# A graph network on one Trainium2 core: the output bias is added to x2 by GpSimd during the qkv projection, not by TensorE in the last layer

## The chip, the cores and the metric

The kernel runs on one core of a Trainium2 chip. A core has five engines that run side by side and meet at semaphores: TensorE (PE; its weight loads are shown as PEld), VectorE (DVE), ScalarE (ACT), GpSimd (POOL) and SyncE (SP), which here only issues DMAs. The metric is the device time of one execution in microseconds, the median of several runs; lower is better.

## What is computed

A graph of 50000 nodes with 256 features and 75000 directed edges (25000 drawn ones and a loop at every node) goes through a block of three graph attention layers and then a layer of dot product attention; each block is added to its input.

```python
h = jnp.maximum(_layernorm(x, axis=-1), 0.0)
x = x + _L0_gnn_ref(h, src, dst, ...)          # three graph attention layers; the sum is x2 of the kernel
h = jnp.maximum(_layernorm(x, axis=-1), 0.0)
x = x + _L1_gnn_ref(h, src, dst, Wq, bq, Wk, bk, Wv, bv, Wo, bo)
# _L1_gnn_ref:
q = (h @ Wq.T + bq).reshape(N, HEAD_DIM, HEADS) * scaling      # k and v alike
s = jnp.einsum('edh,edh->eh', q[row], k[col])                  # softmax over the edges of a node: attn
out = jax.ops.segment_sum(attn[:, None, :] * v[col], row, num_segments=N)
return out.reshape(N, -1) @ Wo.T + bo
```

The last step is thus x2 + mean @ Wo.T + bo for every node; the change moves the place where bo comes in.

## The kernel before

The nodes lie in 392 tiles of 128 rows (a row is a node, 256 float32), handled in 56 batches of BATCH = 7 tiles. The program runs in stages, one behind the other: `sort_and_project` (orders the edges, first projection), two `gat_layer`, `last_gat_layer`, which writes x2 to a DRAM table, then `load_qkv` and `project` (layer norm, ReLU, and the products that give the tables q_table and kv_table), and last `dot_layer`, the attention, which writes the result. Each stage has a program for every engine, in which the order is written out by hand; a loop turn holds four batches, and the last four batches stand behind the loop.

`project` with tag qkv (from L1663). SP loads the rows of x2 into `xin`, four slots of a batch each, four batches ahead (`load`, in which `load_nodes` issues two DMAs, L839 and L840), and stores the batch that is done (`store`: L1716 waits for DVE, L1718 issues one DMA to q_table and one to kv_table). DVE takes a tile's statistics two batches ahead (`statistics`, L1751), and behind the seventh tile of a batch the aggregates (L1758) and the variances (L1760) of that batch. ACT takes the square root of these (`root`, L1824), which stands in its order behind the last tile of a batch, and makes the normalized rows (`relu`, L1832), three tiles ahead, and copies the transposed ones (L1742). PE transposes a tile (`turn_hidden`, L1877) and multiplies it with the weights (`multiply`, L1887, two products for q and k with v, each with two buffers in PSUM). DVE adds the bias as it moves the products to `rows` (`take`, L1778, twice a tile), multiplies q and k of the node itself (`multiply_own`, L1784, both inputs in SBUF) and sums that by head (`sum_own`, L1789). POOL has no program in this stage.

`dot_layer` (from L1911). SP loads x2 by batches (`load_x`) into `x_rows`, which has two halves, and stores them again when the result stands in them. POOL gathers the rows of the edges' other ends (`gather`, L1956, an indirect DMA a tile). For a tile PE spreads q over the edges (`spread_q`, L2158), adds up the messages (`add_up`, L2166), transposes the mean (`turn_mean`, L2174) and multiplies it with Wo (`multiply`): four instructions L2183, and a fifth, L2184, with three rows of ones and the bias in three bfloat16 parts, which adds bo to the same PSUM bank, p_next. p_next has one buffer. DVE computes the logits, the softmax and the mean (L2037, L2042, L2049, L2057, L2065, and once a batch L931 to L1024), and `finish`, L2074, adds p_next to x_rows. L972 is the first instruction of DVE in a loop turn.

Of the kernel before, what the change touches and what calls it, by code (L numbers as in the profile page):

```python
# [4 lines left out]
F32 = mybir.dt.float32  # L5
# [9 lines left out]
F = 256  # L15
# [159 lines left out]
def sort_and_project(nc, k, src, dst, graphs, x, table):  # L175
# [10 lines left out]
    with ExitStack() as ctx:  # L186
# [57 lines left out]
        ready_there, there, ready_back, back = (s.sem(n) for n in ("ready_there", "there", "ready_back", "back"))  # L244
        compared, rows_found, listed, asked, passed = (s.sem(n) for n in (
            "compared", "rows_found", "listed", "asked", "passed"))
        sorted_, dealt, dealt_turned, dealt_taken, flagged, flags_summed, walled, stored = (s.sem(n) for n in (
            "sorted", "dealt", "dealt_turned", "dealt_taken", "flagged", "flags_summed", "walled", "stored"))
        fetched, fetched_before = k.pool_dma[0], k.pool_count[0]
        block = ctx.enter_context(nc.Block())  # L250
# [46 lines left out]
        def _(pool):  # L297
# [15 lines left out]
            for g, graph in enumerate(graphs):  # L313
                pool.dma_start(graph.edges[0:2 * P, :].rearrange("(p r) c -> p (r c)", r=2), pair[0][:, g, :]).then_inc(listed, 16)
                pool.dma_start(graph.edges[2 * P:2 * P + 2, :], none[0:2, 0:P]).then_inc(listed, 16)
            pool.wait_ge(listed, 64)
            pool.wait_ge(asked, 1)

            pool.sem_inc(passed, 1)
            for g, graph in enumerate(graphs):  # L320
                for i in range(BC):
                    for r in range(2):
# [3 lines left out]
                                                bounds_check=2 * P + 1, oob_is_err=False).then_inc(fetched, 16)  # L326
            k.pool_count[0] += 16 * NG * BC * 2
            pool.wait_ge(walled, 1)
            for g, graph in enumerate(graphs):
                pool.dma_start(graph.walls[0:3 * P, :].rearrange("(i p) c -> p i c", p=P),  # L330
                               both[:, g, 0:3, 0:WALL]).then_inc(stored, 16)
                pool.dma_start(graph.walls[3 * P:NBK, :], both[0:NBK - 3 * P, g, 3, 0:WALL]).then_inc(stored, 16)
            pool.wait_ge(stored, 64)

# [484 lines left out]

def load_qkv(nc, k, w_qkv, b_qkv):  # L820

    with ExitStack() as ctx:
        s = Scope(nc, ctx, "weights_qkv")
        loaded = s.sem("loaded")
        block = ctx.enter_context(nc.Block())

        @block.sync
        def _(sp):
            sp.dma_start(k.w_qkv[:], w_qkv.rearrange("(c p) n -> p c n", p=P)).then_inc(loaded, 16)
            sp.dma_start(k.b_qkv_row[:], b_qkv.rearrange("(o n) -> o n", o=1).to_broadcast([P, 3 * F])).then_inc(loaded, 16)  # L830
            sp.wait_ge(loaded, 32)

# [829 lines left out]

def project(nc, k, tag, x, parts, er=None):  # L1663

# [7 lines left out]
    with ExitStack() as ctx:  # L1672
# [10 lines left out]
        product = [[s.ps(f"product{m}{i}", [P, 512]) for i in range(products)] for m in range(len(parts))]  # L1683
        own = s.sb("own", [P, F])
        (own_product, own_summed, passed, chain, chain_scale, variances, roots, scaled, hid, hid_turned, copied, multiplied, taken) = (
            s.sem(n) for n in (
# [20 lines left out]
        def _(sp):  # L1707
            def load(a, last=False):

                sp.wait_ge(hid, a.i * BATCH)  # L1710
                load_nodes(sp, x, xin[:, a.s], a.i, loaded[a.s], last and not padded)

            def store(a):
# [3 lines left out]
                for m, part in enumerate(parts):  # L1717
                    sp.dma_start(part[0][bass.ds(a.i * (BATCH * P), BATCH * P), :].rearrange("(b p) f -> p b f", p=P),  # L1718
                                 rows[m][:, a.q]).then_inc(stored[a.q], 16)

            for h in range(RP):
                load(batch_of(0, h))
            with sp.Fori(0, turns - 2) as turn:
                for h in range(RP):
                    load(batch_of(turn, h + RP))
                    store(batch_of(turn, h))
            for h in range(2 * RP):
                a = batch_of(turns - 2, h)
                if h < RP:
                    load(a.plus(RP), h == RP - 1)  # L1730
                store(a)
            for q in range(2):
                sp.wait_ge(stored[q], 16 * (NBATCH // 2) * len(parts))

        def copy(eng, a, b):
# [175 lines left out]
def dot_layer(nc, k, graph, q_table, kv_table, x_in, x_out):  # L1911
# [4 lines left out]
    with ExitStack() as ctx:  # L1916
# [230 lines left out]
        def _(pe):  # L2147
# [29 lines left out]
            def multiply(a, b):  # L2177
# [4 lines left out]
                for c in range(2):  # L2182
                    nc.tensor.matmul(p_next[:, 0:F], mean_t[:, ring(a, b), c, :], k.w_o[:, c, :], start=(c == 0), stop=False)  # L2183
                nc.tensor.matmul(p_next[:, 0:F], k.ones_b[0:3, :], k.bias_parts[:],  # L2184
                                 start=False, stop=True).then_inc(product, 1)

# [407 lines left out]
def gnn_kernel(nc, x, src, dst, W, al, ar, b, w_qkv, b_qkv, w_o, b_o, out):  # L2594

    with ExitStack() as ctx:
# [11 lines left out]
        tables = [nc.dram_tensor(f"table{i}", (NP, ROW), F32, kind="Internal").ap() for i in range(2)]  # L2608
        x2 = nc.dram_tensor("x2", (NP, F), F32, kind="Internal").ap()
        er_table = nc.dram_tensor("er_table", (NP, HEADS), F32, kind="Internal").ap()  # L2610
        q_table = nc.dram_tensor("q_table", (NP, QROW), F32, kind="Internal").ap()
# [23 lines left out]
        with ExitStack() as late:  # L2635
            k.w_qkv = late.enter_context(nc.sbuf_tensor("w_qkv", [P, 2, 3 * F], F32))
            k.b_qkv_row = late.enter_context(nc.sbuf_tensor("b_qkv_row", [P, 3 * F], F32))
            load_qkv(nc, k, w_qkv, b_qkv)
            project(nc, k, "qkv", x2, [(q_table, QROW, k.w_qkv[:, :, 0:F], F, k.b_qkv_row[:, 0:F]),
                                       (kv_table, 2 * F, k.w_qkv[:, :, F:3 * F], 2 * F, k.b_qkv_row[:, F:3 * F])])  # L2640
        if_crowded, k.pool_count = k.pool_count, if_fit
        with nc.If(crowded == FITS):
            dot_layer(nc, k, by_src, q_table, kv_table, x2, out)
        k.pool_count = if_crowded
# [33 lines left out]
```

## Time and profile before

| | |
|---|---|
| median of 3 runs | 5464.52 us (5459.02 to 5469.26) |
| profiled execution | 5459.3 us, its span 5457.6 us |
| TensorE, busy | 5041.5 us (92%) |
| VectorE, busy | 4698.7 us (86%) |
| ScalarE, busy | 1975.4 us (36%) |
| GpSimd, busy | 1695.5 us (31%) |
| mean granted TensorE clock | 0.975 |

The span goes from the first to the last instruction of the profiled execution. Busy shares are means over stages that differ, so the stages are read one by one, by windows of the span. The granted clock is a share of 2.4 GHz; its lower level is 0.5, 1.2 GHz. An instruction's mean duration is longer than the step from one start to the next where instructions overlap in an engine's pipeline.

### The profile page before, as it was taken

Reading aid. Unit: us, or ns where it says so; the run is one execution under the profiler, and the core shown is the slowest. Engines: PE = TensorE matmul, PEld = TensorE weight load, DVE = VectorE, ACT = ScalarE, POOL = GpSimd, SP = SyncE. Lnnn points to the kernel's source line nnn. Section 1 sums busy time; section 2 is a strip of 40 time slices with the busy share of each in tenths; the row PEclk is TensorE's granted clock in tenths of the full one; section 3 lists DMA queues with packets and bytes.
Section 4 is the critical chain, followed back from the end, with each engine's and each line's share of the span. In section 5 each row is a group of like instructions: output and inputs, shape, how many; then the busy total and the mean of one; then the engine's idle time right before and its main releaser. Section 6 shows DMA issues by size and latency. Waiting matters only on the chain. (4 is left out here: it accounts for less than half of the span.)

```text
span 5457.6 us, 108793 instructions
## 1 busy us (share of the span) xinstructions
PE 5041.5 (92%) x24194; PEld 3588.1 (66%) x24194; DVE 4698.7 (86%) x14482; ACT 1975.4 (36%) x6836; POOL 1695.5 (31%) x1610
## 2 busy tenths in 40 slices
PE   4999799999899999989999979999999889999999
PEld 3777577777677777756666645555555557666666
DVE  7998699999899999968888867777777679999998
ACT  2565355555455555521111122222222222222222
POOL 0001444444254444445555400000000044344432
PEclk9999799999999999989999989999999989999999
DMA  4666455555445555457777745555555477777775
GB/s 133 208 220 202 128 158 157 158 157 158 134 145 158 157 157 158 154 166 241 241 241 241 226 152 182 172 181 174 178 177 176 157 245 250 247 247 251 251 249 181
DMA packets 927321, 1032.64 MB, mean 189 GB/s; under 512 B 77432, under 2 KB 844320, under 8 KB 927144
## 3 DMA queue, kind: packets, MB, share of 16 engines
q1 hardware_dynamic: 838376, 897.74, 50.7%
q0 software_dynamic: 88768, 133.02, 8.2%
q8 instruction: 52, 0.85, 0.1%
q14 instruction: 125, 1.02, 0.1%
HBM read 743.14 MB, written 418.35 MB: 213 GB/s over the span
## 5 line engine op out<-in xcount | busy, mean ns | idle before, releaser
L1085 POOL DMA_INDIRECT kept_rows<-table,gat_place x784 | 812.7, 1037 | 935.7 <-DVE gat_mean L1167 633.8
L1887 PE MATMUL qkv_product<-w_qkv,qkv_hidden_t 128*128 128x256 f32 (+1 forms) x3136 | 1081.1, 488 | 0.0
L1956 POOL DMA_INDIRECT kept_rows<-kv_table,dot_place x392 | 426.0, 1087 | 1846.7 <-DVE dot_place L2028 1255.0
L1282 PE MATMUL gat_p_next<-kept_w_gat,gat_mean_t 128*128 128x280 f32 x3136 | 881.6, 404 | 0.0
L1887 PEld LDWEIGHTS qkv_product<-w_qkv,qkv_hidden_t 128*128 128x128 f32 x3136 | 565.9, 190 | 232.0 <-issue 188.4
L1282 PEld LDWEIGHTS gat_p_next<-kept_w_gat,gat_mean_t 128*128 128x128 f32 x3136 | 577.8, 190 | 151.1 <-DVE gat_mean_t L1174 41.1
L1778 DVE TENSOR_TENSOR qkv_rows<-qkv_product,b_qkv_row 128x256 f32<-128x256 f32 (+1 forms) x784 | 399.9, 552 | 274.8 <-PE qkv_product L1887 272.0
L1421 POOL DMA_INDIRECT kept_rows<-table,gat_place x392 | 427.2, 1090 | 379.2 <-DVE gat_x_rows L1507 175.0
L1264 PE MATMUL gat_p_sum<-kept_rows,gat_onehot 128*128 128x264 f32 x1568 | 504.7, 404 | 20.0 <-DVE kept_rows L1151 3.1
L1347 ACT COPY gat_out_rows<-gat_p_next 128x264 f32<-128x264 f32 x784 | 296.5, 378 | 606.0 <-PE gat_p_next L1282 606.0
L1338 ACT ACTIVATE gat_mean_t<-gat_p_mean,kept_b_col 128x128 f32<-128x128 f32 x1568 | 494.3, 371 | 52.0 <-PE gat_p_mean L1273 45.5
L696 PE MATMUL order_p_product<-kept_w_gat,order_hidden_t 128*128 128x280 f32 x1568 | 441.1, 405 | 0.6 <-ACT order_hidden_t L654 0.6
L2183 PE MATMUL dot_p_next<-kept_w_o,dot_mean_t 128*128 128x256 f32 x1568 | 411.0, 385 | 14.0 <-DVE dot_x_rows L2074 13.9
L1167 DVE TENSOR_TENSOR gat_mean<-gat_p_sum,kept_rows 128x256 f32<-128x256 f32 x784 | 330.6, 422 | 28.9
L1174 DVE SCALAR_TENSOR_TENSOR gat_mean_t<-gat_mean_t 128x256 f32<-128x256 f32 x784 | 326.7, 417 | 18.8 <-ACT gat_mean_t L1338 3.5
L1590 PE MATMUL gat_p_sum<-kept_rows,gat_onehot 128*128 128x264 f32 x784 | 273.3, 431 | 73.7 <-DVE kept_rows L1493 73.6
L2183 PEld LDWEIGHTS dot_p_next<-kept_w_o,dot_mean_t 128*128 128x128 f32 x1568 | 289.2, 192 | 79.2 <-issue 27.5
L1159 DVE SCALAR_TENSOR_TENSOR kept_rows<-gat_p_sum,kept_rows 128x256 f32<-128x256 f32 x784 | 320.9, 409 | 2.1 <-PE gat_p_sum L1264 2.0
L1151 DVE TENSOR_TENSOR kept_rows<-kept_rows,gat_weight 128x256 f32<-128x256 f32 x784 | 316.7, 405 | 0.0
L1273 PE MATMUL gat_p_mean<-kept_ident,gat_mean 128*128 128x128 f32 x1568 | 310.4, 280 | 1.6 <-ACT gat_mean_t L1338 1.6
L1040 ACT COPY gat_onehot_t<-gat_p_turn 128x512 f32<-128x512 f32 x336 | 178.9, 532 | 357.0 <-PE gat_p_turn L1033 355.1
L1877 PEld LDWEIGHTS qkv_turned<-kept_ident,qkv_hidden 128*128 128x128 f32 x784 | 106.3, 142 | 306.1 <-issue 270.2
(258 smaller groups left out, 9537.6 us busy)
## 6 DMA issues: line engine op xcount, KB each, us to landing
kept_rows<-table SPq DMA_DIRECT2D x168, 896.0 KB, 5.3
table<-gat_out_rows SPq DMA_DIRECT2D x112, 924.0 KB, 4.3
kv_table<-qkv_rows SPq DMA_DIRECT2D x56, 1792.0 KB, 9.4
table<-order_rows_out SPq DMA_DIRECT2D x56, 924.0 KB, 4.3
q_table<-qkv_rows SPq DMA_DIRECT2D x56, 924.0 KB, 4.3
dot_q_rows<-q_table SPq DMA_DIRECT2D x56, 924.0 KB, 9.0
x<-gat_x_rows SPq DMA_DIRECT2D x56, 896.0 KB, 5.0
dot_own_v<-kv_table SPq DMA_DIRECT2D x56, 896.0 KB, 9.8
```

Source lines behind the costliest of these rows:

```text
L696: last = nc.tensor.matmul(p_product[n % 2][:, 0:WCOLS], hidden_t[:, n % RP, c, :], k.w_gat[:, 0, c, :], start=(c == 0), stop=(c == 1))
L1085: pool.indirect_dma_start(rows[:, a.s, b, 0, :], None, table_in, bass.IndirectOffsetOnAxis(place[:, a.s, b:b + 1], 0), bounds_check=N - 1, ...
L1167: dve.tensor_tensor(mean[:, q], p_sum[q][:, 0:F], rows[:, a.s, b, 1, 0:F], ALU.add).then_inc(averaged, 1)
L1174: dve.scalar_tensor_tensor(out=v, in0=v, scalar=SLOPE_ACT, in1=v, op0=ALU.mult, op1=ALU.max).then_inc(activated, 1)
L1264: nc.tensor.matmul(p_sum[q][:, 0:ROW], hot.rows[:, a.s, b, :], rows[:, a.s, b, 0, :], start=True, stop=True).then_inc(summed, 1)
L1282: last = nc.tensor.matmul(p_next[q][:, 0:WCOLS], mean_t[:, ring(a, b), c, :], k.w_gat[:, layer + 1, c, :], start=(c == 0), stop=(c == 1))
L1338: last = nc.scalar.activation(mean_t[:, ring(a, b), c, :], p_mean[:, c * P:(c + 1) * P], ACT.Identity, bias=k.b_col[:, layer, c:c + 1])
L1421: pool.indirect_dma_start(rows[:, a.s, b, 0, :], None, table_in, bass.IndirectOffsetOnAxis(place[:, a.s, b:b + 1], 0), bounds_check=N - 1, ...
L1778: last = dve.tensor_tensor(rows[m][:, a.q, b, 0:cols], product[m][r][:, 0:cols], bias, ALU.add)
L1887: last = nc.tensor.matmul(product[m][out][:, 0:cols], hidden_t[:, r, c, :], w[:, c, :], start=(c == 0), stop=(c == 1))
L1956: pool.indirect_dma_start(rows[:, a.s, b, 0:KV], None, kv_table, bass.IndirectOffsetOnAxis(place[:, a.s, b:b + 1], 0), bounds_check=N - 1, ...
L2183: nc.tensor.matmul(p_next[:, 0:F], mean_t[:, ring(a, b), c, :], k.w_o[:, c, :], start=(c == 0), stop=False)
```

## The change

Three things go together. In `project`, POOL gets a program: for every batch it waits until the rows of x2 are loaded, adds the bias `b_o` to all seven tiles in one instruction, out of the slot of `xin` into one of two halves of a free part of `k.rows`, and SP stores that half to a new DRAM table, x2_more. SP's load of a batch now waits until the add that reads the same slot is done, and the add waits until the half that it writes is stored. In `load_qkv`, the bias is broadcast to all partitions as one more row. In `dot_layer`, x2_more is loaded where x2 was, and the product L2184 goes away. Some semaphores of the first stage are shared with later ones, so that there are enough of them.

```diff
@@ def load_qkv(nc, k, w_qkv, b_qkv, b_o):
             sp.dma_start(k.b_qkv_row[:], b_qkv.rearrange("(o n) -> o n", o=1).to_broadcast([P, 3 * F])).then_inc(loaded, 16)
-            sp.wait_ge(loaded, 32)
+            sp.dma_start(k.b_o_row[:], b_o.rearrange("(o n) -> o n", o=1).to_broadcast([P, F])).then_inc(loaded, 16)
+            sp.wait_ge(loaded, 48)
@@ def project(nc, k, tag, x, parts, more, x_more, er=None):
+        x_rows = k.rows[:, 0:2 * BATCH * F].rearrange("p (q b f) -> p q b f", q=2, b=BATCH)
+        added = s.sem("added")
+        more_stored = [s.sem(f"more_stored{i}") for i in range(2)]
...
             def load(a, last=False):
 
                 sp.wait_ge(hid, a.i * BATCH)
+                sp.sem_inc(passed, 1)
+                sp.wait_ge(added, a.i + 1)
                 load_nodes(sp, x, xin[:, a.s], a.i, loaded[a.s], last and not padded)
...
+            def store_more(a):
+                sp.wait_ge(added, a.i + (RP + 1))
+                sp.dma_start(x_more[bass.ds(a.i * (BATCH * P), BATCH * P), :].rearrange("(b p) f -> p b f", p=P),
+                             x_rows[:, a.q]).then_inc(more_stored[a.q], 16)
+
             for h in range(RP):
                 load(batch_of(0, h))
             with sp.Fori(0, turns - 2) as turn:
                 for h in range(RP):
                     load(batch_of(turn, h + RP))
+                    store_more(batch_of(turn, h))
                     store(batch_of(turn, h))
...
             for q in range(2):
+                sp.wait_ge(more_stored[q], 16 * (NBATCH // 2))
                 sp.wait_ge(stored[q], 16 * (NBATCH // 2) * len(parts))
+
+        @block.gpsimd
+        def _(pool):
+            def add_more(a):
+                pool.wait_ge(loaded[a.s], (a.round + 1) * 32)
+                pool.wait_ge(more_stored[a.q], a.pairs * 16)
+                pool.tensor_tensor(x_rows[:, a.q], xin[:, a.s], more.unsqueeze(1).to_broadcast([P, BATCH, F]),
+                                   ALU.add).then_inc(added, 1)
+
+            pool.sem_inc(added, RP)
+            with pool.Fori(0, turns) as turn:
+                for h in range(RP):
+                    add_more(batch_of(turn, h))
@@ def dot_layer, multiply:
                 for c in range(2):
-                    nc.tensor.matmul(p_next[:, 0:F], mean_t[:, ring(a, b), c, :], k.w_o[:, c, :], start=(c == 0), stop=False)
-                nc.tensor.matmul(p_next[:, 0:F], k.ones_b[0:3, :], k.bias_parts[:],
-                                 start=False, stop=True).then_inc(product, 1)
+                    last = nc.tensor.matmul(p_next[:, 0:F], mean_t[:, ring(a, b), c, :], k.w_o[:, c, :],
+                                            start=(c == 0), stop=(c == 1))
+                last.then_inc(product, 1)
@@ def gnn_kernel
+        x2_more = nc.dram_tensor("x2_more", (NP, F), F32, kind="Internal").ap()
...
-            dot_layer(nc, k, by_src, q_table, kv_table, x2, out)
+            dot_layer(nc, k, by_src, q_table, kv_table, x2_more, out)
```

## Rows read from the trace of the kernel before

**Rows 1.** Windows: us, then PE, PEld, DVE, ACT, POOL busy, clock, DMA share, GB/s.
```profile
3184.00:4354.00 1170.00, 1114.71 (x3917) 660.79 (x3916) 871.19 (x2486) 336.94 (x835) 0.00 (x0) 1.00 0.52 172
...
4420.00:5458.00 1038.00, 999.04 (x4941) 717.06 (x4939) 975.14 (x3053) 268.61 (x919) 396.90 (x364) 0.98 0.72 240
```

**Rows 2.** Timeline of a qkv batch: start us, us, instruction, [idle before and its releaser].
```profile
3709.66 0.17 DVE L1760 TENSOR_SCALAR qkv_rstd<-qkv_mv 128x7 f32<-128x7 f32 x1
...
3709.87 0.21 ACT L1824 ACTIVATE qkv_rstd<-qkv_rstd 128x7 f32<-128x7 f32 x1 [7.80 <-DVE qkv_rstd L1760]
...
3710.38 0.40 SPq L1718 DMA_DIRECT2D q_table<-qkv_rows  x1
...
3710.79 0.43 PE L1877 MATMUL qkv_turned<-kept_ident,qkv_hidden 128*128 128x128 f32 x2 [0.95 <-ACT qkv_hidden L1832]
...
3710.96 0.42 SPq L1718 DMA_DIRECT2D kv_table<-qkv_rows  x1
...
3713.69 1.29 SPq L840 DMA_DIRECT2D qkv_xin<-x  x1
...
3726.18 0.42 DVE L1784 TENSOR_TENSOR qkv_own<-qkv_rows 128x256 f32<-128x256 f32 x1
...
3727.93 1.02 DVE L1778 TENSOR_TENSOR qkv_rows<-qkv_product,b_qkv_row 128x256 f32<-128x256 f32 x2 [0.66 <-PE qkv_product L1887]
...
3728.99 0.42 DVE L1784 TENSOR_TENSOR qkv_own<-qkv_rows 128x256 f32<-128x256 f32 x1
...
3730.50 0.17 DVE L1760 TENSOR_SCALAR qkv_rstd<-qkv_mv 128x7 f32<-128x7 f32 x1
```

**Rows 3.** Waits in the qkv stage, 3184 to 4354: us in total, times, longest.
```profile
PE qkv_turned L1877 <- ACT qkv_hidden L1832: 54.4, 54, 1.3
```

**Rows 4.** Waits in the dot layer, 4420 to 5400.
```profile
DVE dot_with_own L972 <- issue: 36.1, 12, 3.5
...
PE dot_p_sum L2166 <- DVE kept_rows L2049: 16.7, 12, 1.9
...
DVE dot_x_rows L2074 <- PE dot_p_next L2184: 8.8, 8, 1.5
```

**Rows 5.** Timeline of PE around one tile's product in the dot layer.
```profile
4800.76 0.61 PE L2158 MATMUL dot_p_q<-dot_q_rows,dot_onehot_t 128*128 128x264 f32 x2
4801.20 1.03 PE L2183 MATMUL dot_p_next<-kept_w_o,dot_mean_t 128*128 128x256 f32 x4
...
4802.37 0.55 PE L1033 MATMUL dot_p_turn<-kept_ident,dot_onehot 128*128 128x128 f32 x3
```

**Rows 6.** The chain that ended last: start us, us, what; here three turn ends.
```profile
4639.23 2.59 issue
4713.22 2.85 issue
...
4790.24 2.64 issue
```

**Rows 7.** Windows, behind the turn end at 4487; columns as in rows 1.
```profile
4493.00:4500.00 7.00, 6.12 (x17) 4.38 (x18) 5.44 (x19) 0.60 (x3) 3.33 (x4) 0.51 0.86 284
```

**Rows 8.** Waits in the dot layer's last part, 5400 to 5458.
```profile
DVE dot_x_rows L2074 <- PE dot_p_next L2184: 7.8, 14, 1.5
```

**Rows 9.** POOL's groups by line, whole span: busy us, mean ns.
```profile
L309 POOL MEMSET order_window<- 128x3072 f32 x1 | 2.7, 2659 | 0.0
...
L91 POOL TENSOR_SCALAR_AFFINE_SELECT kept_ident<-kept_ones 128x128 f32<-128x128 f32 x1 | 0.3, 286 | 0.1
```

**Rows 10.** DMA issues: count, KB each, median us from issue to landing.
```profile
kv_table<-qkv_rows SPq DMA_DIRECT2D x56, 1792.0 KB, 9.4
...
qkv_xin<-x SPq DMA_DIRECT2D x56, 256.0 KB, 9.1
```

**Rows 11.** The gathers of POOL, 4420 to 5400: duration ns min/median/max.
```profile
L1956 POOL DMA_INDIRECT kept_rows<-kv_table,dot_place x364: 992/998/1704, 4421.0 to 5384.7; - x182
```

**Rows 12.** Timeline of DVE and POOL in the dot layer, around one gather.
```profile
4804.29 1.08 DVE L1024 TENSOR_TENSOR dot_onehot<-kept_iota,kept_local 128x896 f32<-128x896 f32 x1
...
4804.57 1.68 POOL L1956 DMA_INDIRECT kept_rows<-kv_table,dot_place  x1 [0.31 <-issue]
```

More of the change, by code:

```diff
@@ L244, in sort_and_project @@
         ready_there, there, ready_back, back = (s.sem(n) for n in ("ready_there", "there", "ready_back", "back"))
[L245 to L249, printed above, removed]
+        compared, rows_found, asked, passed = (s.sem(n) for n in ("compared", "rows_found", "asked", "passed"))
+        sorted_, dealt, dealt_turned, dealt_taken, flagged, flags_summed, walled = (s.sem(n) for n in (
+            "sorted", "dealt", "dealt_turned", "dealt_taken", "flagged", "flags_summed", "walled"))
+        fetched, listed, stored = k.pool_dma[0:3]
+        fetched_before, listed_before, stored_before = k.pool_count[0:3]
         block = ctx.enter_context(nc.Block())
@@ L315, in _ @@
                 pool.dma_start(graph.edges[2 * P:2 * P + 2, :], none[0:2, 0:P]).then_inc(listed, 16)
-            pool.wait_ge(listed, 64)
+            pool.wait_ge(listed, listed_before + 64)
             pool.wait_ge(asked, 1)
@@ L326, in _ @@
                                                 bounds_check=2 * P + 1, oob_is_err=False).then_inc(fetched, 16)
-            k.pool_count[0] += 16 * NG * BC * 2
+            for i, n in enumerate((16 * NG * BC * 2, 64, 64)):
+                k.pool_count[i] += n
             pool.wait_ge(walled, 1)
@@ L332, in _ @@
                 pool.dma_start(graph.walls[3 * P:NBK, :], both[0:NBK - 3 * P, g, 3, 0:WALL]).then_inc(stored, 16)
-            pool.wait_ge(stored, 64)
+            pool.wait_ge(stored, stored_before + 64)
         @block.vector
@@ L817, in _, with load_qkv @@
             dve.sem_inc(split, 1)
-def load_qkv(nc, k, w_qkv, b_qkv):
+def load_qkv(nc, k, w_qkv, b_qkv, b_o):
     with ExitStack() as ctx:
@@ L1660, in _, with project @@
             over_batches(act, first, batch)
-def project(nc, k, tag, x, parts, er=None):
+def project(nc, k, tag, x, parts, more, x_more, er=None):
     padded = x.shape[0] == NP
@@ L1730, in _ @@
                     load(a.plus(RP), h == RP - 1)
+                store_more(a)
                 store(a)
             for q in range(2):
+                sp.wait_ge(more_stored[q], 16 * (NBATCH // 2))
                 sp.wait_ge(stored[q], 16 * (NBATCH // 2) * len(parts))
+        @block.gpsimd
[9 more added lines that the diff above has]
+                    add_more(batch_of(turn, h))
         def copy(eng, a, b):
@@ L2637, in gnn_kernel @@
             k.b_qkv_row = late.enter_context(nc.sbuf_tensor("b_qkv_row", [P, 3 * F], F32))
-            load_qkv(nc, k, w_qkv, b_qkv)
+            k.b_o_row = late.enter_context(nc.sbuf_tensor("b_o_row", [P, F], F32))
+            load_qkv(nc, k, w_qkv, b_qkv, b_o)
             project(nc, k, "qkv", x2, [(q_table, QROW, k.w_qkv[:, :, 0:F], F, k.b_qkv_row[:, 0:F]),
-                                       (kv_table, 2 * F, k.w_qkv[:, :, F:3 * F], 2 * F, k.b_qkv_row[:, F:3 * F])])
+                                       (kv_table, 2 * F, k.w_qkv[:, :, F:3 * F], 2 * F, k.b_qkv_row[:, F:3 * F])],
+                    k.b_o_row[:], x2_more)
         if_crowded, k.pool_count = k.pool_count, if_fit
         with nc.If(crowded == FITS):
-            dot_layer(nc, k, by_src, q_table, kv_table, x2, out)
+            dot_layer(nc, k, by_src, q_table, kv_table, x2_more, out)
         k.pool_count = if_crowded
```

## The prediction, made before the changed kernel was built or run

> **What bounds the kernel now.** I read the views in this order: busy time and granted clock by stage, then one batch of the stage that gets new work in order of time, then the same for the stage that loses work. The stage windows [rows 1] show two stages that the change touches. The qkv projection takes 1170 us with TensorE (PE) busy 1115 us, VectorE (DVE) 871 us and GpSimd (POOL) doing nothing; the dot layer takes 1038 us with PE busy 999 us and DVE 975 us. Averages don't say which of two nearly full engines sets the pace, so the waits are needed.
>
> In the qkv stage a batch of seven tiles lasts 20.84 us: DVE's L1760, once a batch, starts at 3709.66 and again at 3730.50 [rows 2]. Within a batch PE sets the pace: DVE is idle 0.66 us ahead of each L1778, waiting for a product, and the tiles follow at 2.81 us (L1784 at 3726.18 and 3728.99). The end of a batch is different. ScalarE (ACT) has stood for 7.80 us in front of its square root L1824, which waits for DVE's variances L1760; only behind it come the activations that feed PE, and PE is idle 0.95 us until the first of them is there [rows 2]. That hole stands 54 times in the stage [rows 3]. So a delay of DVE in the first tiles of a batch is worked off at 0.66 us a tile, while a delay of its last tile goes through L1760 and L1824 straight into the length of the batch.
>
> In the dot layer DVE follows without a gap. In 4420 to 5400 it waits in two places only: 36.1 us in 12 waits at L972, where a loop turn ends, and 8.8 us in 8 waits at L2074 for L2184, the bias product that goes away [rows 4]. PE, for its part, waits 16.7 us in 12 times for DVE, once a turn [rows 4]; 1.4 us out of a turn of 74 us is all the slack that it has. DVE sets the pace, PE is close behind.
>
> **The dot layer.** Removed: 392 products L2184 with their weight loads, from PE; DVE, POOL and the DMAs do what they did, since x2_more has the shape of x2. The two L2158 ahead of it take 0.44 us from start to start (4800.76 to 4801.20), a step of 0.22 us for one product of about this size, so the four L2183 need 0.87 us; the next operation starts after 1.17 us (4802.37) [rows 5]. That is 0.30 us a tile, 118 us of PE's time. Nearly all of it is beside the path: at full clock no wait of DVE ends with L2184, so PE will stand 0.30 us longer in front of DVE. What is late next is DVE itself. Two places pay. Turns are 74.0 us long (4639.23 to 4713.22), but one of three is 77.0 us (to 4790.24) [rows 6]: there the granted clock is 0.51, the lower of its two levels (1.2 GHz), for 7 us [rows 7], PE is behind, and DVE waits. Of the 3.0 us that such a turn loses, the bias product's 0.30 us counts double at half clock for some 1.5 tiles, 0.9 us; four such turns of twelve give 3.6 us. At the end, 5400 to 5458, DVE waits 7.8 us in 14 waits for L2184 [rows 8]; I take 3 us of them. Sum: 6.6 us gained. Bounds: all of both, 12 + 8 = 20 us gained; or a loss of 24 us, if the longer stand of PE at a turn's end brings a fall of the clock at all 12 and not at four (8 x 3.0 us).
>
> **The qkv stage, what rides for free.** SP issues one more transfer of 896 KB a batch, behind the load and ahead of the store of q and kv. Its DMA engines are 0.52 busy at 172 GB/s [rows 1]; 51.4 MB more makes that 0.65, and the dot layer runs at 0.72. Loads have two batches of time, stores one, so I count nothing, and SP stands idle there from 3715 to 3731. If that cover went, it would be 3.1 us a batch (917 KB at 298 GB/s, below). SP's added wait for the adds has only the load of four batches on behind it, and the add it waits for is two batches old: nothing. The one more broadcast row, 128 KB at 172 GB/s, is 0.8 us at the start; taken as 1 us.
>
> **The add itself.** POOL adds 7x256 = 1792 numbers a partition, with both inputs in SBUF, 56 times. No row has such an add. Nearest below: the memset L309 writes 3072 in 2659 ns, 0.87 ns each, so 1.55 us. Nearest above, and nearer in kind as it reads SBUF too: L91 takes 286 ns for 128, 2.23 ns each, so 4.0 us [rows 9]. I take 4.0 us. Beside a batch of 20.84 us POOL has room for either. By the Trainium skill (GPSIMD Engine Reference, Performance versus the Vector engine) such an add of 2048 takes 4497 ns, an estimate of 3.9 us for 1792; the sum would be some 5 us less.
>
> When does it run? It waits for the landing of the transfer from the same half of x_rows two batches back. That is issued behind L840, at about 3715.1 [rows 2]. The kv store issued at 3710.96 lands after 9.4 us, the load issued at 3713.69 after 9.1 us, at 3722.8 [rows 2, 10]. So 924 + 1792 + 896 KB, 3.70 MB, took 12.4 us from 3710.4, 298 GB/s, and 917 KB behind them land 3.1 us later, at 3725.9. The add then runs from about 3726.0, give or take 1.5 us, to 3730.0: over L1784 of the sixth tile (3726.18) or the seventh (3728.99), at the worst place in the batch.
>
> **Does it hold DVE up?** L1784 multiplies two rows that both lie in SBUF. One pattern of rows bears on it: gathers of POOL take 998 ns in the median and 1704 ns at most, and one that starts 0.28 us into DVE's L1024, 1.08 us long and with both inputs in SBUF, takes 1.68 us [rows 11, 12]. It lost the 0.7 us that L1024 still had to run. So POOL and such a DVE instruction don't reach SBUF together. No row shows the reverse, DVE held by POOL, since a gather moves no tile through POOL. The cost lies between nothing and the whole overlap. I take the whole, as the only rows on the matter show a wait to the end of the other's instruction. The Trainium skill (SBUF — State Buffer, Who interferes with whom) states that a DVE instruction with two SBUF inputs and a POOL instruction that reads SBUF exclude each other, the first to issue keeping the port until it is done; by that rule this is the outcome, and without it the sum is that of the first rival. The stretched gather agrees, for the one direction.
>
> Price: if POOL is first, the sixth tile's L1784 starts at 3730.0 and not at 3726.18; one idle time of 0.66 us is worked off, and the seventh tile is 3.1 us late. If that L1784 is first, POOL runs from 3726.6 to 3730.6 and the seventh tile's L1784 starts 1.6 us late. Over the uncertain start that is 1.4 to 3.1 us, in the mean 2.3 us, and all of it goes through L1760 into the batch: 54 x 2.3 = 124 us. At 1.55 us for the add it would be 0 to 0.7 us, 19 us in all; at 3.1 us throughout, 167 us.
>
> **The clock.** PE's hole at a batch's end grows from 0.95 to 3.2 us. In this stage the clock is granted in full [rows 1]; in the dot layer 4 of 12 turn ends, with holes of 1.4 us in the mean, are followed by a fall for 7 us, which would cost a stage paced by PE 3.5 us each. At that share it is 54 x 4/12 x 3.5 = 63 us, and none is the other end. I take the middle, 31 us; if every batch fell, 189 us.
>
> **Sum.** The profiled execution took 5459.3 us (span 5457.6 us and 1.7 us around it). 5459.3 - 6.6 + 1 + 124 + 31 = 5608.7 us. The median of the runs is 5464.5 us, 5.2 us more: 5614 us.
>
> **Rivals.** First, on the other side: the add doesn't reach L1784's last two tiles, as DVE isn't held by POOL at all, or as the add is short or early. The point from which it decides: a hold of the sixth tile's L1784 is felt beyond 0.7 us, of the fifth tile's beyond 1.3 us, and an add under 2.4 us long that starts behind the sixth tile's L1784 is over by 3728.99 and costs nothing. Then 5464.5 - 6.6 + 1 = 5459 us, no change that can be told. For it: DVE never waits for a gather in 4420 to 5400. Second: as the first, and PE's new slack covers all of the slow turns and of the tail: 5464.5 - 20 + 1 = 5446 us, faster. Against it: PE must still give p_sum and the product within each tile, so its slack doesn't carry over. Third: the hold is whole and the clock falls after nearly every batch: 5464.5 - 6.6 + 1 + 167 + 189 = 5815 us.
>
> **How the numbers follow.** The forecast (the add holds L1784 up, 5500 to 5720 us) has 0.55; the first rival 0.29, the second 0.09, the third 0.07. The bounds of the forecast's case: 19 us for a short add gives 5478 us, 167 + 63 us gives 5689 us. The range is 5450 to 5720 us: it takes in the first rival and leaves out the third and most of the second. A measurement of this kernel tells a change from none at about 0.2%, 11 us. Faster has 0.09, the same 0.29, slower 0.55 + 0.07 = 0.62.
>
> **What would show it.** Right: the batch in the qkv stage is some 23 us; L1784, now 2.81 us apart, has a start some microseconds late once a batch, or lasts that much longer than 0.42 us; POOL's add is near 4 us and starts 16 us after L1760; ACT's wait at L1824 is about 10 us; the clock column of that stage shows falls; the dot layer is 6 us shorter and PE's waits for DVE have grown to some 9 us a turn. Wrong: L1784 keeps its place while the add is running (no hold); the add begins in the first four tiles, where the idle times absorb it; or batches stay at 20.84 us. In the dot layer, DVE idle beyond the turn ends would mean that my reading of the pace is wrong.

## The result: slower by 2.8%, and the profile after

The changed kernel takes 5617.4 us in the median of 4 runs (5612.1 to 5627.4), the kernel before 5464.1 us (5459.0 to 5469.3). The ratio is 1.0283, its 95% interval 1.0265 to 1.0300. The prediction was 5614 us. The profiled execution of the changed kernel took 5627.4 us, its span 5625.7 us.

First the stage windows, which answer to [rows 1]; the columns are us, then PE, PEld, DVE, ACT and POOL busy, the granted clock, the DMA share and GB/s.

```profile
3188.00:4523.00 1335.00, 1190.87 (x3913) 705.75 (x3911) 997.13 (x2488) 335.56 (x832) 215.63 (x54) 0.93 0.58 189
4589.00:5626.00 1037.00, 935.84 (x4542) 706.41 (x4540) 971.97 (x3049) 274.01 (x919) 399.87 (x364) 0.97 0.72 240
```

The qkv stage is 165 us longer, the dot layer is as long as it was. PE's work in the qkv stage is the same, but its clock is now 0.93 in the mean and was 1.00; DVE is busy 126 us more, with the same instructions. Where the granted clock drops to its lower level, 0.5, this text speaks of a fall; where an instruction of DVE stands beside one of POOL, of a hold.

The next lines are one batch of the qkv stage in order of time (start, us, instruction, in brackets the idle time before it and what ended it). They answer to [rows 2]; L1812, L1788, L1852, L1905 and L842 are what L1784, L1760, L1824, L1877 and L840 were.

```profile
3708.68 0.42 DVE L1812 TENSOR_TENSOR qkv_own<-qkv_rows 128x256 f32<-128x256 f32 x1
3708.86 4.08 POOL L1755 TENSOR_TENSOR kept_rows<-qkv_xin,b_o_row 128x1792 f32<-128x1792 f32 x1 [20.13 <-DMA x_more<-kept_rows]
...
3711.48 1.74 DVE L1812 TENSOR_TENSOR qkv_own<-qkv_rows 128x256 f32<-128x256 f32 x1
...
3714.31 0.17 DVE L1788 TENSOR_SCALAR qkv_rstd<-qkv_mv 128x7 f32<-128x7 f32 x1
...
3714.52 0.21 ACT L1852 ACTIVATE qkv_rstd<-qkv_rstd 128x7 f32<-128x7 f32 x1 [9.10 <-DVE qkv_rstd L1788]
...
3715.44 0.43 PE L1905 MATMUL qkv_turned<-kept_ident,qkv_hidden 128*128 128x128 f32 x2 [2.25 <-ACT qkv_hidden L1860]
...
3715.71 4.52 PE L1915 MATMUL qkv_product<-w_qkv,qkv_hidden_t 128*128 128x256 f32 x8
...
3718.47 1.28 SPq L842 DMA_DIRECT2D qkv_xin<-x  x1
...
3719.95 1.15 SPq L1730 DMA_DIRECT2D x_more<-kept_rows  x1
```

POOL's add begins at 3708.86, 0.18 us into the sixth tile's L1812, and is over at 3712.94. The seventh tile's L1812 should take 0.42 us; it begins at 3711.48 and ends at 3713.22, 0.28 us behind POOL. All 54 holds in this trace end 0.28 or 0.29 us behind POOL's end, whenever they began. The rest of the chain is as the prediction had it: L1788 is late, ACT waits 9.10 us in front of the root (7.80 before), PE's hole is 2.25 us (0.95 before). Then comes what was priced too low: the eight L1915 behind the hole take 4.52 us. The same eight behind the hole of [rows 2] took 2.83 us:

```profile
3711.06 2.83 PE L1887 MATMUL qkv_product<-w_qkv,qkv_hidden_t 128*128 128x256 f32 x8
```

In the changed kernel the clock has fallen; the window of the seven us has 0.76 in its column:

```profile
3715.00:3722.00 7.00, 6.56 (x18) 4.03 (x19) 3.79 (x11) 3.46 (x9) 0.00 (x0) 0.76 0.89 314
```

Three more lines, of the groups by line, the tile's view (duration ns min/median/max, first and last start) and the DMA issues (KB each, us to landing):

```profile
L1755 POOL TENSOR_TENSOR kept_rows<-qkv_xin,b_o_row 128x1792 f32<-128x1792 f32 x56 | 223.5, 3992 | 1141.7 <-DMA x_more<-kept_rows 1078.2
```

```profile
L1812 DVE TENSOR_TENSOR qkv_own<-qkv_rows x392: 424/426/4242, 3192.6 to 4522.2; 128x256 f32<-128x256 f32 x196
```

```profile
x_more<-kept_rows SPq DMA_DIRECT2D x56, 896.0 KB, 10.9
```

The add takes 3992 ns, the transfer to x2_more lands 10.9 us after its issue. The first and last start of the product of q and k give a measure of the stage that serves for all runs below: 1329.6 us here. The same view of the kernel before:

```profile
L1784 DVE TENSOR_TENSOR qkv_own<-qkv_rows x392: 424/425/427, 3189.1 to 4354.3; 128x256 f32<-128x256 f32 x196
```

That is 1165.2 us, so the stage lost 164.4 us.

Taken batch by batch from one L1788 to the next, the 54 batches are 166 us longer than before, in two parts. From the start of the held product to the next L1788 they take 89 us more: the holds, less what idle time behind them takes off. From L1788 to the start of the held product they take 77 us more, and in the nine batches in which the clock stays up this part is nil. So it is the price of the falls, of which there are 43; PE's busy time, up by 76 us in the windows with its instructions as before, says the same.

The waits of the qkv stage (us in total, times, longest) answer to [rows 3]:

```profile
PE qkv_turned L1905 <- ACT qkv_hidden L1860: 137.8, 54, 4.2
```

### The profile page after: what moved, and what is told of

The parts are those of the page before. It is cut to its first block and busy times, and to the rows that moved or that the text cites. A ratio compares the mean times of both kernels' runs of the same rounds, so it can differ in the third digit from the quotient of the medians.

```text
span 5625.7 us, 108489 instructions
## 1 busy us (share of the span) xinstructions
PE 5056.0 (90%) x23802; PEld 3625.6 (64%) x23802; DVE 4824.2 (86%) x14482; ACT 1980.7 (35%) x6836; POOL 1921.9 (34%) x1666
## 5 line engine op out<-in xcount | busy, mean ns | idle before, releaser
L1915 PE MATMUL qkv_product<-w_qkv,qkv_hidden_t 128*128 128x256 f32 (+1 forms) x3136 | 1150.0, 513 | 4.4 <-DVE qkv_rows L1806 4.4
L1915 PEld LDWEIGHTS qkv_product<-w_qkv,qkv_hidden_t 128*128 128x128 f32 x3136 | 607.7, 204 | 262.2 <-issue 210.1
L1755 POOL TENSOR_TENSOR kept_rows<-qkv_xin,b_o_row 128x1792 f32<-128x1792 f32 x56 | 223.5, 3992 | 1141.7 <-DMA x_more<-kept_rows 1078.2
L2211 PE MATMUL dot_p_next<-kept_w_o,dot_mean_t 128*128 128x256 f32 x1568 | 434.0, 401 | 69.3 <-DVE dot_x_rows L2102 58.3
L1905 PEld LDWEIGHTS qkv_turned<-kept_ident,qkv_hidden 128*128 128x128 f32 x784 | 110.9, 149 | 397.5 <-issue 356.7
L1905 PE MATMUL qkv_turned<-kept_ident,qkv_hidden 128*128 128x128 f32 x784 | 163.5, 293 | 170.1 <-ACT qkv_hidden L1860 170.1
## 6 DMA issues: line engine op xcount, KB each, us to landing
x_more<-kept_rows SPq DMA_DIRECT2D x56, 896.0 KB, 10.9
```

What stands on the lines that cost most here:

```text
L1915: last = nc.tensor.matmul(product[m][out][:, 0:cols], hidden_t[:, r, c, :], w[:, c, :], start=(c == 0), stop=(c == 1))
L2211: last = nc.tensor.matmul(p_next[:, 0:F], mean_t[:, ring(a, b), c, :], k.w_o[:, c, :], start=(c == 0), stop=(c == 1))
```

## The experiments

The theory: POOL's add, which reads SBUF, shuts out DVE's product of q and k, which has two inputs in SBUF, until it is done; the add falls on a batch's last tiles, so the hold lengthens the batch; PE's longer hole brings falls of the clock on top. The main rivals: the 51 MB of further stores or SP's longer queue; any long instruction of POOL; and, for the dot layer, a gain as predicted. All ratios are against the kernel before on the same chips.

### The dot layer's part alone

```diff
 (kernel before, dot_layer, multiply)
-                    nc.tensor.matmul(p_next[:, 0:F], mean_t[...], k.w_o[:, c, :], start=(c == 0), stop=False)
-                nc.tensor.matmul(p_next[:, 0:F], k.ones_b[0:3, :], k.bias_parts[:],
-                                 start=False, stop=True).then_inc(product, 1)
+                    last = nc.tensor.matmul(p_next[:, 0:F], mean_t[...], k.w_o[:, c, :], start=(c == 0), stop=(c == 1))
+                last.then_inc(product, 1)
```

> The kernel before, with only the bias product of the dot layer taken out (the bias is left out of the result, x2 is loaded as before). Theory: DVE sets the pace, PE's 0.30 us a tile become standing time, and the longer standing time at a turn's end brings more falls of the granted clock (10 in the loop in the changed kernel, 4 before), which eat the gain: 5464 us, give or take 6, with 8 to 12 falls. Rival (the prediction's step): the slow turns and the tail get shorter and nothing is given back: 5457 us, with 4 falls.

Measured: 5454.0 us, ratio 0.9987 (0.9977 to 0.9996). So there is a gain, 2 to 13 us, and the theory's 5464 us was too high. Where it is shows in the chain that ended last (start, us, what), which marks the loop's turn ends. Of the kernel before, the first and the last of the twelve:

```profile
4487.31 3.31 issue
...
5315.10 2.62 issue
```

and of this one:

```profile
4484.46 3.46 issue
...
5312.79 2.52 issue
```

Eleven turns take 827.8 us before and 828.3 us here: the loop gained nothing. From the last mark to the end of the span it is 142.5 us before (5457.6) and 138.2 us here (5451.0): 4.3 us are gained in the tail. In the loop the clock falls behind 7 turn ends, and neither behind 4 as before nor behind the 8 to 12 of the theory. A turn with a fall takes 76.1 us in the mean here and 77.3 us before; one without takes 74 us in both. So each slow turn is 1.2 us shorter, and three more slow turns take that back. PE waits for DVE at the turns' ends 21.8 us in 12 times and not 16.7 us [rows 4], and within the tiles far more than before:

```profile
PE dot_p_next L2183 <- DVE dot_x_rows L2074: 56.0, 150, 1.0
...
PE dot_p_sum L2166 <- DVE kept_rows L2049: 21.8, 12, 2.4
```

The kernel before, in 4420 to 5400:

```profile
PE dot_p_next L2183 <- DVE dot_x_rows L2074: 12.2, 12, 1.0
```

### The qkv stage's part alone

```diff
 (changed kernel, with the dot layer's bias product put back)
-            dot_layer(nc, k, by_src, q_table, kv_table, x2_more, out)
+            dot_layer(nc, k, by_src, q_table, kv_table, x2, out)
 (and in multiply the fifth product, as in the kernel before)
```

> The changed kernel with the dot layer of before: POOL adds and SP stores x2_more, nobody loads it, the bias product is back. Theory: the whole loss is made in the qkv stage, and the dot layer gives nothing: 5617 us, give or take 6, with some 43 falls of the clock in the qkv stage and 4 in the dot loop. Rival: the dot layer's change gained the predicted 6.6 us: 5624 us.

Measured: 5626.9 us, ratio 1.0300 (1.0282 to 1.0317). The whole loss is made in the qkv stage, which takes 1329.5 us here from the first to the last product of q and k. The time is 9 us above the changed kernel's median and nearer to the rival's 5624 us, but the single times overlap (5616 to 5631 us here, 5612 to 5627 us there). The traces give less. In the changed kernel the marks of the turn ends are

```profile
4654.92 3.51 issue
...
5486.75 3.17 issue
```

so its eleven turns take 831.8 us, 4 us more than before, with 9 falls in the loop, and its tail takes 138.9 us, 4 us less than before. With the bias product back the falls are 4 again, the turns take 827.8 us and the tail 142.3 us. So the dot layer's part is worth 4 us where it stands alone and nothing in this trace of the changed kernel.

### Without the addition

```diff
-                pool.tensor_tensor(x_rows[:, a.q], xin[:, a.s], more.unsqueeze(1).to_broadcast([P, BATCH, F]),
-                                   ALU.add).then_inc(added, 1)
+                pool.sem_inc(added, 1)
 (and both halves of the buffer are set to zero once, ahead of the loop)
```

> The changed kernel without POOL's addition: POOL goes through the same waits and only counts on, and SP stores a zeroed half of the buffer (so x2 and bias are missing from the result). Every transfer, wait and queue stays. Theory (the add holds DVE up): the batch is back at 20.85 us, no falls in the qkv stage, 5455 to 5466 us. Rival (the transfer of 51 MB more, or SP's longer queue, makes the loss): 5600 us and more.

Measured: 5460.2 us, ratio 0.9994 (0.9985 to 1.0004). The view of the product of q and k:

```profile
L1814 DVE TENSOR_TENSOR qkv_own<-qkv_rows x392: 424/426/426, 3191.6 to 4356.9; 128x256 f32<-128x256 f32 x196
```

1165.3 us from first to last, as before the change. The transfer, SP's waits and the semaphores are all still there and cost nothing that can be told. This rival falls.

### One of DVE's two inputs moved to PSUM

```diff
 (multiply_own; the bank is given back to PE behind it and not behind take)
-                dve.tensor_tensor(own[:], rows[0][:, a.q, b, 0:F], rows[1][:, a.q, b, 0:F], ALU.mult)...
+                dve.tensor_tensor(own[:], product[0][r][:, 0:F], rows[1][:, a.q, b, 0:F], ALU.mult)...
```

> The changed kernel, but DVE's product of q and k reads q out of its PSUM bank and not from SBUF, so that it has one input in SBUF (q's bias is left out of a node's own logit). POOL's add is untouched. Theory (the two meet at SBUF's read side, and only where DVE has two inputs there): the instruction keeps some 0.42 us while the add runs, the batch is back at 20.9 us, 5455 to 5468 us. Rival (any DVE instruction is held while POOL streams a tile): the hold stays or moves to the next DVE instruction, 5600 us and more.

Measured: 5459.6 us, ratio 0.9994 (0.9984 to 1.0003). The lines of one batch in order of time:

```profile
3711.21 3.98 POOL L1755 TENSOR_TENSOR kept_rows<-qkv_xin,b_o_row 128x1792 f32<-128x1792 f32 x1 [17.20 <-DMA x_more<-kept_rows]
...
3711.28 0.42 DVE L1812 TENSOR_TENSOR qkv_own<-qkv_product,qkv_rows 128x256 f32<-128x256 f32 x1
3714.08 0.42 DVE L1812 TENSOR_TENSOR qkv_own<-qkv_product,qkv_rows 128x256 f32<-128x256 f32 x1
```

The add is where it was and as long as it was; two products of q and k run through it in 0.42 us each. So what made the product wait is its second SBUF input.

It isn't the only thing of DVE that waits. The variances L1788, a TENSOR_SCALAR with one input in SBUF, take 0.17 us alone, but stood in this kernel where the add was still running, up to 1.30 us, and ended 0.03 us behind it. Once the hold was this long:

```profile
3271.78 3.97 POOL L1755 TENSOR_TENSOR kept_rows<-qkv_xin,b_o_row 128x1792 f32<-128x1792 f32 x1 [18.16 <-DMA x_more<-kept_rows]
...
3274.48 1.30 DVE L1788 TENSOR_SCALAR qkv_rstd<-qkv_mv 128x7 f32<-128x7 f32 x1
```

In the other six cases of the stage it was 0.03 to 0.29 us, so the stage is 1166.9 us, 1.7 us above the kernel before.

### The add in seven pieces

```diff
-                pool.tensor_tensor(x_rows[:, a.q], xin[:, a.s], more.unsqueeze(1).to_broadcast([P, BATCH, F]),
-                                   ALU.add).then_inc(added, 1)
+                for b in range(BATCH):
+                    last = pool.tensor_tensor(x_rows[:, a.q, b, :], xin[:, a.s, b, :], more, ALU.add)
+                last.then_inc(added, 1)
```

> The changed kernel with POOL's add of 1792 numbers a partition split into seven of 256, one a tile, at the same place. Theory (the hold lasts to the end of POOL's instruction): DVE's product of q and k is held for one piece of some 0.6 us at most, batches of 20.9 to 21.3 us, hardly a fall of the clock in the qkv stage, 5460 to 5480 us. Rival (the seven pieces follow so closely that DVE gets its turn only behind the last): the hold and 5600 us and more stay.

Measured: 5467.2 us, ratio 1.0011 (1.0001 to 1.0020).

```profile
L1813 DVE TENSOR_TENSOR qkv_own<-qkv_rows x392: 424/426/1012, 3191.8 to 4371.5; 128x256 f32<-128x256 f32 x196
```

The longest hold is now 0.6 us (1012 less 424 ns), less than one piece, which takes 0.71 us. The stage is 1179.7 us, 14.5 us above the kernel before, and its clock never falls; 47 of the 70 holds are on the seventh tile, where no idle time is behind them. A hold lasts to the end of the instruction of POOL that makes it, and DVE gets its turn between two pieces.

### The whole add, earlier in the batch's idle time

```diff
                 pool.wait_ge(more_stored[a.q], a.pairs * 16)
+                pool.wait_ge(hid, a.i * BATCH + HID0)
                 pool.tensor_tensor(x_rows[:, a.q], xin[:, a.s], more.unsqueeze(1).to_broadcast([P, BATCH, F]),
```

> The changed kernel with one more wait of POOL: the whole add of 4 us starts only when ScalarE has done the last tile's activation of the batch before, that is 3 us behind the square root, over the product of q and k of the second tile and no longer over that of the sixth or seventh. Theory (a hold early in the batch is worked off at 0.66 us a tile): 54 holds of some 2 us remain, but the batch is 20.9 us, no falls in the qkv stage, 5455 to 5466 us. Rival (every hold costs what it lasts, wherever it is): 54 x 2 us stay, 5560 us and more.

Measured: 5459.5 us, ratio 0.9992 (0.9983 to 1.0002). A batch in order of time, and the groups by line of DVE's product in this kernel, with the busy sum and the mean in ns:

```profile
3713.17 0.21 ACT L1853 ACTIVATE qkv_rstd<-qkv_rstd 128x7 f32<-128x7 f32 x1 [7.80 <-DVE qkv_rstd L1789]
...
3716.32 3.97 POOL L1756 TENSOR_TENSOR kept_rows<-qkv_xin,b_o_row 128x1792 f32<-128x1792 f32 x1 [16.87 <-ACT qkv_hidden L1861]
...
3718.29 2.29 DVE L1813 TENSOR_TENSOR qkv_own<-qkv_rows 128x256 f32<-128x256 f32 x1
```

```profile
L1813 DVE TENSOR_TENSOR qkv_own<-qkv_rows 128x256 f32<-128x256 f32 x392 | 267.6, 683 | 13.5
```

Each of the 54 holds is still there, 2.29 us for 0.42 us, 101 us in all (267.6 us, and 166.6 us in the write only kernel below). The batch doesn't feel them: ACT waits 7.80 us in front of the root, as before the change, and the window of the stage shows the full clock in spite of 94 us more of DVE's time than in [rows 1]. The stage is 1166.2 us, 1 us above the kernel before.

```profile
3191.00:4358.00 1167.00, 1110.23 (x3902) 657.99 (x3900) 965.27 (x2486) 334.21 (x828) 219.10 (x55) 1.00 0.66 216
```

So it is the place in the batch that decides, and not the sum of the holds.

### PE kept at work in its hole

```diff
 (qkv stage, PE, in front of the transposes of the batch's fourth tile)
+                    if b == 1:
+                        n, r, _ = block_of(a, b + 2)
+                        pe.wait_ge(copied, n)
+                        for _ in range(14):
+                            nc.tensor.transpose(turned[r][:, 0:P], k.ident[:], k.ident[:])
```

> The changed kernel with 14 more transposes on PE, 1.5 us of work whose result is overwritten, put where PE waits at the end of a batch for the first activation behind the square root. The hold is untouched. Theory (of the loss in the qkv stage about half is the hold, 54 x 1.5 us, and half the falls of the clock that follow PE's longer standing, 43 x 1.9 us): the falls go away, the batch is 22.3 to 22.6 us, 5530 to 5550 us. Rival (the hold makes the whole 3.1 us a batch, as the prediction had most of it): 5610 us and more, falls or not.

Measured: 5571.9 us, ratio 1.0204 (1.0187 to 1.0220): between the two expectations, nearer to the theory's. The window of the stage and the product of q and k:

```profile
3188.00:4461.00 1273.00, 1209.91 (x4674) 751.94 (x4672) 980.43 (x2484) 334.69 (x829) 218.13 (x54) 0.99 0.61 198
```

```profile
L1812 DVE TENSOR_TENSOR qkv_own<-qkv_rows x392: 424/426/4229, 3187.3 to 4460.6; 128x256 f32<-128x256 f32 x196
```

With 1.5 us of useless work a batch the stage is 56 us shorter than in the changed kernel (1273.3 us for 1329.6 us). The holds are as long as ever, up to 4229 ns; the clock is 0.99 for 0.93, and falls 7 times for 43. So the falls had cost at least those 56 us. The rest, 1273.3 - 1165.2 = 108 us, is the holds' part and the 7 falls that are left; batch by batch, as above, it is 93 us from the held product on and 14 us ahead of it, where the changed kernel has 89 and 77 us. The theory's end was missed by these 14 us and by a holds' part of 93 us, where it had 81.

### The late add, and PE kept at work at the dot layer's turn ends

```diff
 (the late add, and in dot_layer, PE, in front of the batch's first add_up)
+                    if b == 0 and a.h == 0:
+                        n, q = a.n(b + 3)
+                        pe.wait_ge(averaged, n + (AHEAD - 1))
+                        for _ in range(16):
+                            nc.tensor.transpose(p_sum[q][:, 0:P], k.ident[:], k.ident[:])
```

> The kernel with the late add, and in the dot layer 16 more transposes on PE, 1.75 us of work whose result is overwritten, where PE waits for DVE at the end of a loop turn. Theory (what the taken out bias product gives in the dot layer is lost to falls of the clock behind the turns' ends): the falls in the dot loop go, all turns are 73.8 to 74.2 us, 5437 to 5447 us, below the kernel before. Rival (the turns lose their 2 to 3 us to something else, as the loop's jump): 5455 to 5466 us as with the late add alone.

Measured: 5450.3 us over 11 runs, ratio 0.9976 (0.9967 to 0.9986). This one beats both kernels, by 13 us (0.24%) and 167 us, though it stays 3 us above the range expected. The chain's marks:

```profile
4492.83 3.37 issue
...
5312.73 2.89 issue
```

Eleven turns take 819.9 us, 8 us less than before the change (827.8 us), and the clock falls behind 2 of them. With the late add alone the turns take 828.5 us, with 7 falls; so five falls fewer are worth 8.6 us, and the theory holds in that the falls eat time in the loop. Of the 8 us below the kernel before, some 6 us come from the two of its 4 falls that are gone too, each 3.2 us (77.3 less 74.1 us), and only the rest from the product taken out. Whether the same transposes in the kernel before, with its bias product, would give those 6 us as well, no run shows. The two slow turns that are left make up the 3 us to the expected range.

### A POOL instruction that only writes, and one with a single input

```diff
-                pool.tensor_tensor(x_rows[:, a.q], xin[:, a.s], more.unsqueeze(1).to_broadcast([P, BATCH, F]),
-                                   ALU.add).then_inc(added, 1)
+                pool.memset(k.rows[:, 2 * BATCH * F + a.q * 4608:2 * BATCH * F + (a.q + 1) * 4608], 0.0).then_inc(added, 1)
 (or)
+                pool.tensor_copy(x_rows[:, a.q], xin[:, a.s]).then_inc(added, 1)
 (in both a counting step of POOL stands ahead; for the memset the stored halves are set to zero once)
```

> The changed kernel with POOL's add replaced by a memset of 4608 numbers a partition, which only writes SBUF and at 0.87 ns a number lasts 4.0 us, as long as the add, at the same place (what SP stores is a zeroed buffer, so x2 and bias are missing from the result). Theory (POOL's reads keep DVE's second SBUF input waiting): no hold, DVE's product of q and k keeps 0.42 us, 5455 to 5466 us. Rival (any long instruction of POOL beside it holds it, by its writes too): holds to the memset's end as with the add, 5600 us and more.

Measured: 5465.2 us, ratio 0.9997 (0.9987 to 1.0006). In order of time:

```profile
3712.27 0.43 DVE L1815 TENSOR_TENSOR qkv_own<-qkv_rows 128x256 f32<-128x256 f32 x1
3712.34 3.94 POOL L1757 MEMSET kept_rows<- 128x4608 f32 x1 [17.00 <-DMA x_more<-kept_rows]
...
3715.07 0.43 DVE L1815 TENSOR_TENSOR qkv_own<-qkv_rows 128x256 f32<-128x256 f32 x1
```

```profile
L1815 DVE TENSOR_TENSOR qkv_own<-qkv_rows 128x256 f32<-128x256 f32 x392 | 166.6, 425 | 13.5
```

The memset is as long as the add and stands over the same instruction, which keeps its 0.43 us: POOL's writes don't hold the product of q and k. They do hold another instruction of DVE, the variances (L1791 here):

```profile
3271.38 3.94 POOL L1757 MEMSET kept_rows<- 128x4608 f32 x1 [17.93 <-DMA x_more<-kept_rows]
...
3274.22 1.13 DVE L1791 TENSOR_SCALAR qkv_rstd<-qkv_mv 128x7 f32<-128x7 f32 x1
```

The memset ends at 3275.32, L1791 at 3275.35. This was the longest such hold in the stage. Together they make 1.4 us, and behind this one the clock fell once; the stage is 1168.2 us, 3.0 us above the kernel before. So what POOL must do to hold DVE depends on DVE's instruction: the product with two SBUF inputs waits for POOL's reads, the TENSOR_SCALAR for an instruction that only writes, too.

> The changed kernel with POOL's add replaced by a copy of the same 1792 numbers a partition, one SBUF input and no bias (the bias is missing from the result). Theory (reading at all is enough): DVE's product of q and k is still held to the end of the copy, which is shorter, 1.6 to 2.5 us; the hold is then up to some 2 us in part of the batches, 5460 to 5510 us. Rival (it takes two inputs on POOL's side): no instruction of DVE above 0.5 us, 5455 to 5466 us.

Measured: 5463.5 us, ratio 0.9998 (0.9988 to 1.0008); the time would fit either side, the trace decides.

```profile
3752.12 1.68 POOL L1756 COPY kept_rows<-qkv_xin 128x1792 f32<-128x1792 f32 x1 [18.27 <-DMA x_more<-kept_rows]
3752.42 1.66 DVE L1812 TENSOR_TENSOR qkv_own<-qkv_rows 128x256 f32<-128x256 f32 x1
```

The copy ends at 3753.80, the product of q and k at 3754.08, 0.28 us later, as with the add. One input on POOL's side is enough; but the copy is 1.68 us long and mostly runs between two of DVE's products, so 14 of the batches are touched, and the stage is 1172.4 us, 7 us above the kernel before.

## Why the prediction came out right, and which terms were off

The forecast, 5614 us for a measured 5617 us, had the right mechanism, but that the time came out within 3 us is luck: two of its terms were off in opposite directions, a third in part, and the errors nearly cancelled. By its steps:

- **What bounds the stages.** Right. In the qkv stage a delay of DVE's last tile goes through the variances and ACT's root into the batch, and one in the early tiles is worked off: the late add has 101 us of holds and loses nothing.
- **The add's length.** Right: 4.0 us from the row of L91, measured 3992 ns. The Trainium skill's figure (GPSIMD Engine Reference, Performance versus the Vector engine) gives an estimate of 3.9 us, and the trace agrees. That the row of L91 gave the right price was luck, though. The prediction took it as nearer in kind because it reads SBUF, but the copy reads SBUF and takes 1.68 us for the 1792 numbers, near the memset's bound of 1.55 us. A piece of 256 numbers takes 0.71 us and the whole add 3.98 us, so an add costs 2.1 ns a number and some 0.17 us besides; L91 is short, and 286 ns for 128 numbers can be largely such a fixed part.
- **Its place.** Right in the main: predicted 16 us behind the variances, over the sixth or the seventh tile. Measured, it begins 16 to 18 us behind them in nearly all batches. In the trace's 54 batches it held the sixth tile's product 42 times, the fifth's 6 times and the seventh's 6 times; ten adds, the shown one among them, found the product of the tile before running. In a batch with a fall the tiles come 1 to 3 us later, so the add meets an earlier tile than in a batch without.
- **Whether it holds DVE.** Right, for its whole length: the add's 54 holds all end 0.28 us behind it. The prediction had this only from the reverse case, a gather stretched by L1024 [rows 11, 12]. The rule of the Trainium skill (SBUF — State Buffer, Who interferes with whom) was the forecast's mechanism, and for the product of q and k the runs agree with it: two SBUF inputs on DVE's side are needed, reads on POOL's side are needed, and the product stands to POOL's end. In the other order the ten adds that found a product running are at most 0.27 us longer (4.25 for 3.98 us). What the prediction didn't look for are the variances, a TENSOR_SCALAR with one SBUF input, which POOL holds too, even by a memset; in the changed kernel the add is over by then, but for two of these variances ahead of the stage's first product, which take 0.88 and 1.00 us.
- **The price of the hold.** Too high: 2.3 us a batch was taken, 124 us; it is 1.6 us, 89 us. Measured, the holds sum to 296.0 - 166.6 = 129.4 us in the groups by line,

```profile
L1812 DVE TENSOR_TENSOR qkv_own<-qkv_rows 128x256 f32<-128x256 f32 x392 | 296.0, 755 | 13.5
```

  with the 166.6 us of the write only kernel as the time without a hold. That is 2.4 us each, since the add began mostly some 1 to 2 us ahead of the product that it held, not right in front of it. The 42 on the sixth tile have one idle time behind them, the 6 on the fifth two, and 41 us are worked off there.
- **The clock.** Too low: 31 us was taken, as the middle of none and 63 us; it is 77 us. Both of its factors were off. The share of 4 in 12, from the dot layer's holes of 1.4 us, was too small for holes of 2.6 us (137.8 us in 54): the clock fell behind 43 of 54. The price of 3.5 us a fall was too high: it is 1.8 us, as 34 of the 43 falls lasted 3.4 us and not 7 us. The run that keeps PE at work bears out the size: 36 falls fewer, 56 us less.
- **The dot layer.** 6.6 us was taken: 3 us in the tail and 3.6 us in the slow turns. Where the product alone is taken out the tail gave 4.3 us, and a slow turn is 1.2 us shorter, near the 0.9 us taken; but the loop as a whole gave nothing, because the clock falls behind 7 turn ends and no longer 4. In the changed kernel's trace it falls behind 9, and the loop is 4 us longer. This is the bound that the prediction named, a longer stand of PE that brings more falls, and it did part of its work. One reading was short: PE's 16.7 us are not all of its waits for DVE, as L2183 waits 12.2 us besides, and with the product gone both together are 6.5 us a turn, not 9 us.
- **What rides for free.** Right: without the addition the transfer, SP's wait and the broadcast row leave the stage at 1165.3 us and the whole at a ratio of 0.9994; the broadcast row, ahead of the stage, can't be told from nothing.

So the sum was closer than its terms: 124 + 31 = 155 us stood against 89 + 77 = 166 us.

## What to carry to other kernels

Before work goes to an idle POOL, look at what DVE does at that moment: here an instruction with two SBUF inputs stood until POOL's reading instruction was over, and a TENSOR_SCALAR until even a memset was. So cut such work into pieces so short that a hold fits into DVE's idle time, or start it where the idle time behind it works the hold off; each cost a line or two here and took the 2.8% back. A delay is priced by its place in the cycle, not by its sum, and where it makes PE stand longer the falls of the clock behind the hole come on top: here 77 us beside 89 us, and a little useless work in the hole took 56 us back.

## What the runs showed that I had not expected

- A fall of PE's clock came behind 43 of 54 holes of 2.6 us in the mean, and behind none of 54 holes of 1.0 us; in the dot loop, where the holes grew from 1.4 to 1.8 us in the mean, behind 7 of 12 turns for 4. Each cost 1.8 us in the qkv stage (77 us by 43).
- Fourteen transposes whose result is thrown away, 1.5 us of PE's time a batch, made the stage 56 us shorter.
- A held product of q and k ends 0.28 or 0.29 us behind POOL's instruction (0.27 us behind the copy), although alone it takes 0.42 us. So it is as if 0.14 us of it were over when POOL ends; what DVE does in that part no run shows.
- A TENSOR_SCALAR of DVE with 7 numbers a partition and one SBUF input stood beside POOL's add and beside its memset, for up to 1.3 us, and ended 0.03 us behind POOL each time.
